# Queue order around the gate product, softmax in PSUM and another turn of the x3 banks in a signature, attention and mixture-of-experts kernel

## The chip, the cores and the metric

The kernel runs on one core of a Trainium2 chip. The metric is the device time of one execution in microseconds (us).

## The reference

128 sequences of 64 steps in 7 channels go through three blocks. The first turns each sequence into running path signatures up to depth 4 and projects them to 128 features, which gives 63 tokens a sequence. The other two are residual blocks:

```python
h = _L0_tok_ref(x, W, b)
h = h + _L0_attn_ref(_layernorm(h), Wq, Wk, Wv)
h = h + _L0_ffn_ref(_layernorm(h), w_gate, w1, w2, w3, w_sg, w_su, w_sd)
...
attn = softmax(scores, axis=1)
return einsum('bqk,bko->bqo', attn, v)
...
scores = xf @ w_gate.T
top_vals, top_idx = top_k(scores, 6)
expert_weights = softmax(top_vals, axis=-1)
x1 = silu(einsum('td,eid->tei', xf, w1))
x3 = einsum('td,eid->tei', xf, w3)
y = einsum('tei,eid->ted', x1 * x3, w2)
routed = einsum('ted,te->td', y, comb)
shared = silu(xf @ w_sg.T) * (xf @ w_su.T) @ w_sd.T
return (routed + shared).reshape(orig_shape)
```

All 64 experts (64 wide each) are computed densely for every token and weighted by `comb`, which is zero for all but six of them. The shared expert is 256 wide.

## The kernel before, in words

**Two stages.** The signature stage runs over the 63 steps and writes the tokens to DRAM (`h_tokens`); it ends at about 473 us. The rest is the feed-forward stage with the attention in it: 16 groups of 8 sequences, 504 tokens a group. Within a group the hidden features are worked through in 34 *pairs* q of 128 features: pairs 0 and 1 are the shared expert, pairs 2 to 33 two experts each. fp32 products are made from a high and a low part, three matmuls for each.

**One pair, by engine.** The order is written out by hand in one `pairs` function per engine, each a list of instructions with semaphore waits:

- TensorE: `up` makes x1 (three matmuls, L1073, L1074, L1083) and x3 (L1079, L1080, L1087) of pair q, then `down` adds pair q-4 to the output (L1112, L1113, L1115). Nine matmuls over 504 columns.
- ScalarE: `silu` of pair q (L612), then `high_part` of pair q-1 (L618), a rounding copy of the product.
- GpSimd: `scale` (L489) multiplies silu by the routing weights of pair q, which a DMA spreads over the partitions (`cbb`, two buffers of four pairs, L361). Pairs 0 and 1 have no scaling. It waits for the product of pair q-2, whose buffer it reuses.
- VectorE: `hidden` (L891), the gate product x3 times the scaled silu, in place in the x3 bank; then `low_part` of pair q-1 (L896), product minus high part.

x1 has two PSUM banks: `x1_hi` of q waits for the silu of q-2. x3 has four: `x3_hi` (L1079) waits for the low part of the last pair in the same bank, as `X3_SLOT` lists them.

**Attention in between.** While group g goes through pairs 7 to 30, the attention and the gate of group g+1 are done in single steps; `RUN` says behind which pair each step stands on its engine. On VectorE the steps of a pair stand between its product and the low part of the pair before. The steps that matter here: `exp` (ScalarE, pair 15), `v` (VectorE, 16: row sums, reciprocal, scaled values), `pe_out` and `h2` (19), `var2`, `rstd2`, `xn2` (20 to 22), the gate matmul, `score`, `top`, `gsub` (25), `taken` and ScalarE's `gexp` (26), `comb` (27), `pe_combT` and `combT` (30). exp and silu are in different tables of ScalarE, so each exp has a table load ahead of it and one behind it. The small matmuls and transposes share one PSUM bank, `pa`; the gate's logits are its first 256 columns, copied to `score` in SBUF, from which `gsub` (L850) makes `ex`, L582 the exponential, L865 to L871 the weights `comb`.

**DMA queue.** SyncE issues all DMAs in order: the `cbb` loads of a group, the load of the next tokens (which waits for `h2`), the store of `combT`, the first `cbb` loads of the next group. The first of these waits for the stored weights and for the scaling of pair 29.

**Group 0** has its attention done ahead of its pairs. Then pairs 0 and 1, the transposes of comb, pairs 2 to 4, a wait for `combT`, 16 matmuls that fill time (`spin`, L1004, into `pa`), then pairs 5 and 6 and the loop:

```python
pairs(0, range(EARLY, LAG + 1), prev=False)
pe.wait_ge(s_ac, AC["combT"])
spin(pa, SPIN["cbb"])
pairs(0, range(LAG + 1, HEAD), prev=False)
```

Of the kernel before, what the change touches and what calls it, by code (L numbers as in the profile page):

```python
# [24 lines left out]
ALU = mybir.AluOpType  # L25
ACT = mybir.ActivationFunctionType
AX_X = mybir.AxisListType.X

P = 128
# [4 lines left out]
NE = 64  # L34
# [11 lines left out]
PT = GB // 2  # L46
TP = 64
GT = GB * T
TT = 2 * T
NQ = 2 + NE // 2  # L50
# [32 lines left out]
def audio_tower(nc, x, tgrid, wt, bias, wq, wk, wvt, wgt, ffw, out):  # L83
# [6 lines left out]
    with ExitStack() as ctx:  # L90
# [3 lines left out]
        def sb(name, shape, dt=F32, scope=ctx):  # L94
            return scope.enter_context(nc.sbuf_tensor(name, shape, dt))
# [18 lines left out]
        steps = sb("steps", [P, T, PK], F32, s1)  # L114
# [32 lines left out]
        v_sb = sb("v_sb", [P, PT, D])  # L147
        h2 = sb("h2", [P, PT, D])
        x2n = sb("x2n", [P, GT])
        ex = sb("ex", [P, PT, NE])  # L150
        h_tok = sb("h_tok", [P, PT, D])
        att = sb("att", [P, PT, P])
        yT = sb("yT", [P, PT, 2, TP])
# [11 lines left out]
        combT = sb("combT", [P, PT // 2, TT])  # L165
        taken = sb("taken", [P, PT, NE + 2])
        top = sb("top", [P, PT, 8])
        mask = sb("mask", [P, PT, NE])
        spare = sb("spare", [P, 4])
        gsum = sb("gsum", [P, PT])  # L170
        grs = sb("grs", [P, PT])
# [339 lines left out]
        def _(act):  # L511
# [47 lines left out]
            def act_step(g, name):  # L559
                if name == "xnT":  # L560
                    act.wait_ge(s_pe, g * 8 + 1)
                    nc.scalar.activation(xnT[:].rearrange("p a b -> p (a b)"), pa[:], ACT.Copy).then_inc(s_ac, 1)
                if name == "pT":
                    act.wait_ge(s_pe, g * 8 + 2)
                    nc.scalar.activation(pT[:].rearrange("p a b -> p (a b)"), pa[:], ACT.Copy).then_inc(s_ac, 1)
                if name == "exp":
                    act.wait_ge(s_dv, g * N_DV + DV["sub"])
                    for b in range(2):
                        v = att[b * TP:(b + 1) * TP, :, b * TP:b * TP + T]
                        nc.scalar.activation(v, v, ACT.Exp).then_inc(s_ac, 1)  # L570
                if name == "x2T":
                    act.wait_ge(s_pe, g * 8 + 6)
                    after(act, s_xlo, g)
                    compact(x2n[:], pa[:]).then_inc(s_ac, 1)
                if name == "score":
                    act.wait_ge(s_pe, g * 8 + 7)
                    nc.scalar.activation(score[0:TT, :, 0:NE],
                                         pa[0:TT, 0:PT * NE].rearrange("p (a e) -> p a e", a=PT),
                                         ACT.Copy).then_inc(s_ac, 1)
                if name == "gexp":  # L580
                    act.wait_ge(s_dv, g * N_DV + DV["gsub"])
                    nc.scalar.activation(ex[0:TT], ex[0:TT], ACT.Exp).then_inc(s_ac, 1)  # L582
                if name == "combT":
                    act.wait_ge(s_pe, g * 8 + 8)
                    after(act, s_comb, 32 * g)
                    nc.scalar.activation(combT[:].rearrange("p a t -> p (a t)"), pa[:, 0:GT // 2], ACT.Copy).then_inc(s_ac, 1)
# [70 lines left out]
        def _(dve):  # L657
# [135 lines left out]
            def normalise(g, src, norm):  # L793
                dve.wait_ge(s_rstd, g * 2 + norm + 1)
                for p in range(PT):
                    ts(xn[:, p, :], src[:, p, :], mv[:, p, 0:1], rstd[:, p:p + 1],
                       ALU.subtract, ALU.mult).then_inc(s_dv, 1)

            def dve_step(g, name):
                base = g * N_DV  # L800
                if name == "var1":
# [44 lines left out]
                if name == "gsub":  # L846

                    dve.wait_ge(s_dv, base + DV["top"])
                    nc.vector.memset(top[0:TT, :, TOPK:8], SENTINEL).then_inc(s_dv, 1)
                    nc.vector.tensor_tensor(ex[0:TT], score[0:TT, :, 0:NE],  # L850
                                            top[0:TT, :, 0:1].to_broadcast([TT, PT, NE]),
                                            ALU.subtract).then_inc(s_dv, 1)
                if name == "taken":
                    wait_apart(dve, s_dv, base + DV["gsub"] - 1, 3)
# [6 lines left out]
                if name == "comb":  # L861
                    dve.wait_ge(s_dv, base + DV["taken"])
                    dve.wait_ge(s_ac, g * 8 + AC["gexp"])
                    k = DV["comb"]
                    nc.vector.tensor_tensor(mask[0:TT], mask[0:TT], ex[0:TT], ALU.mult).then_inc(s_dv, 1)  # L865
                    dve.wait_ge(s_dv, base + k - 3)
                    nc.vector.tensor_reduce(gsum[0:TT], mask[0:TT], AX_X, ALU.add).then_inc(s_dv, 1)
                    dve.wait_ge(s_dv, base + k - 2)
                    nc.vector.reciprocal(grs[0:TT], gsum[0:TT]).then_inc(s_dv, 1)
                    dve.wait_ge(s_dv, base + k - 1)  # L870
                    nc.vector.tensor_tensor(comb[0:TT], mask[0:TT], grs[0:TT].unsqueeze(2).to_broadcast([TT, PT, NE]),  # L871
                                            ALU.mult).then_inc(s_dv, 1)

            NAMES = ("var1", "xn1", "sub", "v", "h2", "var2", "xn2", "top", "gsub", "taken", "comb")
# [5 lines left out]
            def hidden(g, q):  # L880
                n = g * NQ + q
                dve.wait_ge(s_x3, n + 1)

                if q < 2:
                    dve.wait_ge(s_silu, n + 1)
                    factor = sig[:, q % 2, :]
                else:
                    dve.wait_ge(s_sc, g * (NQ - 2) + q - 1)
                    factor = scaled[:, q % 2, :]
                hid = x3_ps[:, X3_SLOT[q], 0:GT]  # L890
                nc.vector.tensor_tensor(hid, hid, factor, ALU.mult).then_inc(s_h, 1)  # L891

            def low_part(g, q):
                dve.wait_ge(s_hi, g * NQ + q + 1)
                k = HID_SLOT[q]
                nc.vector.tensor_tensor(hid_lo[:, k, :], x3_ps[:, X3_SLOT[q], 0:GT], hid_hi[:, k, :].bitcast(F32),  # L896
                                        ALU.subtract).then_inc(s_lo, 1)
# [7 lines left out]

            def pairs(g, qs, attention=False, prev=True):
                for q in qs:
                    hidden(g, q)
                    if attention:
                        for name in NAMES:  # L910
                            if q == RUN[name]:
                                dve_step(g + 1, name)
                    if q >= LO_LAG:
                        low_part(g, q - LO_LAG)
                    elif prev:
                        low_part(g - 1, NQ - LO_LAG + q)
                    if attention and q == NQ - 2:
                        x_low(g + 1)
                    if q == HEAD - 1 and prev:
                        finish(g - 1)  # L920
# [240 lines left out]
HID_SLOTS = 5  # L1161
HID_SLOT = [q % HID_SLOTS for q in range(NQ)]
X3_SLOTS = 4
X3_SLOT = [q % X3_SLOTS for q in range(NQ - 6)] + [0, 1, 2, 0, 1, 2]

HI_LAG, LO_LAG = 1, 1
N_PRE = 10
# [7 lines left out]
for _name, _ops in (("var1", 8), ("xn1", 4), ("sub", 4), ("v", 4), ("h2", 1), ("var2", 8), ("xn2", 4),  # L1175
# [5 lines left out]
AC = {"xnT": 1, "pT": 2, "exp": 4, "x2T": 5, "score": 6, "gexp": 7, "combT": 8}  # L1181

RUN = {"keep": 8, "var1": 7, "rstd1": 8, "xn1": 9, "pe_xnT": 11, "xnT": 11, "pe_pT": 12, "pT": 12,
       "pe_score": 13, "pe_v": 15, "sub": 13, "exp": 15, "v": 16, "pe_out": 19, "h2": 19, "var2": 20,
       "rstd2": 21, "xn2": 22, "pe_x2T": 24, "x2T": 24, "pe_gate": 25, "score": 25, "top": 25, "gsub": 25,
       "taken": 26, "gexp": 26, "comb": 27, "pe_combT": 30, "combT": 30}


# [26 lines left out]
```

## Time and profile before

| | |
|---|---|
| median of 3 runs | 1796.17 us (1795.3 to 1796.34) |
| profiled execution | 1796.19 us |
| its span, first to last instruction | 1794.4 us |
| TensorE busy | 1716.7 us (96%) |
| VectorE busy | 1324.5 us (74%) |
| ScalarE busy | 841.2 us (47%) |
| GpSimd busy | 981.5 us (55%) |
| mean granted TensorE clock | 0.991 |

Matmuls overlap: one of 504 columns is shown with some 0.39 us, but the next starts 0.23 us after it. So the busy share of TensorE hides short waits, and distances from start to start tell more. Group 0 of the feed-forward stage begins at 499.7 us, group 1 at 589.1, group 2 at 668.7, group 15 at 1715.4. All times in rows are in us from the start of the span.

### The profile page before, as it was taken

The numbers are of one execution on the slowest core, as the hardware profiler recorded it, in microseconds if no ns is written. First come the engines' busy times: TensorE is split into PE (matmuls) and PEld (weight loads), VectorE is DVE, ScalarE is ACT, GpSimd is POOL, SyncE is SP. The second block draws the span as 40 slices with busy tenths as digits, with TensorE's granted clock in tenths as the row PEclk, the third lists the DMA queues.
The fourth block names the chain that finished last, engine by engine and source line by source line (L and its number), as shares of the span: only waits on it lengthen the run. The fifth ranks groups of instructions, "written<-read, shape, count | busy, mean of one in ns | idle before, by whom it ended". The sixth has DMA issues, their size and how long they took to land.

```text
span 1794.4 us, 30454 instructions
## 1 busy us (share of the span) xinstructions
PE 1716.7 (96%) x7912; PEld 1400.7 (78%) x7912; DVE 1324.5 (74%) x2983; ACT 841.2 (47%) x1475; POOL 981.5 (55%) x1108
## 2 busy tenths in 40 slices
PE   5999999999989999999999999999999999999998
PEld 4888888888767878787877878787777878787787
DVE  7888888888557676777777686777767677777765
ACT  2111111111045655555656655556656656555654
POOL 5666666655135555555555555555555545455555
PEclk9999999999999999999999999999999999999999
DMA  3001101000044545454544545454544554454453
GB/s 93 28 27 32 33 27 29 27 9 11 13 102 99 124 105 117 101 127 101 121 101 101 121 112 114 97 127 104 117 104 97 121 122 105 102 119 112 104 119 81
DMA packets 104360, 157.16 MB, mean 88 GB/s; under 512 B 11180, under 2 KB 101548, under 8 KB 104336
## 3 DMA queue, kind: packets, MB, share of 16 engines
q1 hardware_dynamic: 104336, 156.87, 37.4%
q8 instruction: 11, 0.18, 0.0%
q14 instruction: 13, 0.11, 0.0%
HBM read 146.49 MB, written 10.32 MB: 87 GB/s over the span
## 4 chain that ended last, share of the span: by engine, by line
PE 63%; issue 18%; DVE 11%; POOL 5%; DMA 1%; ACT 1%; DVEq 0%; POOLq 0%; SPq 0%; ACTq 0%
PE u_ps L940 6%; PE u_ps L942 6%; PE u_ps L941 6%; POOL scaled L489 5%; PE x_ps L1079 4%; PE x_ps L1073 4%; PE x_ps L1083 4%; PE y_ps L1115 4%; PE x_ps L1074 4%; PE y_ps L1113 4%; PE y_ps L1112 4%; PE x_ps L1087 4%; PE x_ps L1080 4%; PE u_ps L962 3%; DVE hid_lo L896 2%
## 5 line engine op out<-in xcount | busy, mean ns | idle before, releaser
L489 POOL TENSOR_TENSOR scaled<-sig,cbb 128x504 f32<-128x504 f32 x512 | 657.3, 1287 | 594.6 <-ACT sig L612 444.6
L891 DVE TENSOR_TENSOR x_ps<-x_ps,scaled 128x504 f32<-128x504 f32 x512 | 351.3, 686 | 338.2 <-POOL scaled L489 335.3
L612 ACT ACTIVATE sig<-x_ps 128x504 f32<-128x504 f32 x544 | 322.1, 592 | 271.8 <-PE x_ps L1083 221.8
L618 ACT ACTIVATE hid_hi<-x_ps 128x504 fp32r<-128x504 f32 x544 | 321.9, 592 | 231.5 <-DVE x_ps L891 211.1
L896 DVE TENSOR_TENSOR hid_lo<-x_ps,hid_hi 128x504 fp32r<-128x504 f32 x544 | 364.3, 670 | 0.6
L1079 PE MATMUL x_ps<-x_hi,w_hi 128*128 128x504 f32 x544 | 219.2, 403 | 48.2 <-DVE hid_lo L896 48.1
L1073 PE MATMUL x_ps<-x_hi,w_hi 128*128 128x504 f32 x544 | 232.2, 427 | 0.0
L1083 PE MATMUL x_ps<-x_lo,w_hi 128*128 128x504 f32 x544 | 215.2, 396 | 0.0
L1074 PE MATMUL x_ps<-x_hi,w_lo 128*128 128x504 f32 x544 | 214.3, 394 | 0.0
L1113 PE MATMUL y_ps<-hid_hi,w_lo 128*128 128x504 f32 x544 | 214.0, 393 | 0.0
L1115 PE MATMUL y_ps<-hid_lo,w_hi 128*128 128x504 f32 x544 | 213.8, 393 | 0.2 <-DVE hid_lo L896 0.2
L1112 PE MATMUL y_ps<-hid_hi,w_hi 128*128 128x504 f32 x544 | 213.8, 393 | 0.0
L1087 PE MATMUL x_ps<-x_lo,w_hi 128*128 128x504 f32 x544 | 213.4, 392 | 0.0
L1080 PE MATMUL x_ps<-x_hi,w_lo 128*128 128x504 f32 x544 | 212.7, 391 | 0.0
L523 ACT ACTIVATE at_hi<-ta_ps 128x512 fp32r<-128x512 f32 x63 | 37.6, 597 | 372.3 <-PE t_ps L951 372.3
L940 PE MATMUL u_ps<-ws_hi,at_hi 128*128 128x512 f32 x504 | 203.4, 404 | 4.7 <-DVE at_xy L728 4.7
L740 DVE SCALAR_TENSOR_TENSOR h_sb<-u_ps,slot,h_sb 128x128 f32<-128x128 f32 x504 | 176.4, 350 | 30.3 <-PE u_ps L962 14.2
L942 PE MATMUL u_ps<-ws_lo,at_hi 128*128 128x512 f32 x504 | 197.7, 392 | 0.0
L941 PE MATMUL u_ps<-ws_hi,at_lo 128*128 128x512 f32 x504 | 197.0, 391 | 0.0
L1079 PEld LDWEIGHTS x_ps<-x_hi,w_hi 128*128 128x128 f32 x544 | 103.6, 190 | 85.6 <-DVE hid_lo L896 65.2
L1073 PEld LDWEIGHTS x_ps<-x_hi,w_hi 128*128 128x128 f32 x544 | 103.9, 191 | 24.5 <-issue 8.4
L1115 PEld LDWEIGHTS y_ps<-hid_lo,w_hi 128*128 128x128 f32 x544 | 103.0, 189 | 23.4 <-DVE hid_lo L896 0.9
(128 smaller groups left out, 2488.4 us busy)
## 6 DMA issues: line engine op xcount, KB each, us to landing
cbb<-routing_weights SPq DMA_DIRECT2D x254, 504.0 KB, 6.4
chunk<-ffw SPq DMA_DIRECT2D x16, 408.0 KB, 3.2
h_tokens<-h_sb SPq DMA_DIRECT2D x63, 64.0 KB, 1.5
out<-y_sb SPq DMA_DIRECT2D x32, 126.0 KB
h_tok<-h_tokens SPq DMA_DIRECT2D x30, 126.0 KB
ws_raw<-wt SPq DMA_DIRECT2D x4, 512.0 KB, 4.9
routing_weights<-combT SPq DMA_DIRECT2D x32, 63.0 KB, 2.1
cbb<-routing_weights SPq DMA_DIRECT2D x8, 126.0 KB, 2.9
```

The costliest lines, as they stand in the source:

```text
L489: nc.gpsimd.tensor_tensor(scaled[:, q % 2, :], sig[:, q % 2, :], cbb[:, k % 2, (q - 2) % BATCH, :], ALU.mult).then_inc(s_sc, 1)
L612: nc.scalar.activation(sig[:, q % 2, :], x1_ps[:, q % 2, 0:GT], ACT.Silu).then_inc(s_silu, 1)
L618: nc.scalar.activation(hid_hi[:, k, :], x3_ps[:, X3_SLOT[q], 0:GT], ACT.Copy).then_inc(s_hi, 1)
L891: nc.vector.tensor_tensor(hid, hid, factor, ALU.mult).then_inc(s_h, 1)
L896: nc.vector.tensor_tensor(hid_lo[:, k, :], x3_ps[:, X3_SLOT[q], 0:GT], hid_hi[:, k, :].bitcast(F32), ALU.subtract).then_inc(s_lo, 1)
L940: nc.tensor.matmul(o, lhs_hi, rhs_hi, start=first, stop=False)
L941: nc.tensor.matmul(o, lhs_lo, rhs_hi, start=False, stop=False)
L942: return nc.tensor.matmul(o, lhs_hi, rhs_lo, start=False, stop=last)
L1073: nc.tensor.matmul(o, w(0, q, w_hi), x_hi[:], start=True, stop=False)
L1079: nc.tensor.matmul(o, w(1, q, w_hi), x_hi[:], start=True, stop=False)
L1083: nc.tensor.matmul(x1_ps[:, q % 2, 0:GT], w(0, q, w_hi), x_lo[:], start=False, stop=True).then_inc(s_x1, 1)
L1115: nc.tensor.matmul(o, w(2, q, w_hi), hid_lo[:, k, :], start=False, stop=q == NQ - 1).then_inc(s_y, 1)
```

## The change

Three things. On VectorE the three parts of a pair (product, steps, low part) keep their order except in two pairs of the stretch with attention: in pair 16, where `v` stands, it is steps, low part, product; in the pair of `comb` it is low part, steps, product. The subtraction, the exponential and the weighting of the gate's softmax read and write the bank `pa` where they used `ex` and `mask` in SBUF; the last product still writes `comb` to SBUF. `X3_SLOT` has its turn of three banks in pairs 0 to 5 where it had it in pairs 28 to 33. And all steps from `pe_out` on stand two pairs earlier.

```diff
-        ex = sb("ex", [P, PT, NE])
+        mask = sb("mask", [P, PT, NE])
...
                 if name == "gexp":
                     act.wait_ge(s_dv, g * N_DV + DV["gsub"])
-                    nc.scalar.activation(ex[0:TT], ex[0:TT], ACT.Exp).then_inc(s_ac, 1)
+                    nc.scalar.activation(pa[0:TT, PT * NE:2 * PT * NE], pa[0:TT, 0:PT * NE], ACT.Exp).then_inc(s_ac, 1)
...
+            logit, weight = (pa[0:TT, k * PT * NE:(k + 1) * PT * NE].rearrange("p (a e) -> p a e", a=PT) for k in range(2))
...
-                    nc.vector.tensor_tensor(ex[0:TT], score[0:TT, :, 0:NE],
-                                            top[0:TT, :, 0:1].to_broadcast([TT, PT, NE]),
+                    nc.vector.tensor_tensor(logit, logit, top[0:TT, :, 0:1].to_broadcast([TT, PT, NE]),
                                             ALU.subtract).then_inc(s_dv, 1)
...
-                    nc.vector.tensor_tensor(mask[0:TT], mask[0:TT], ex[0:TT], ALU.mult).then_inc(s_dv, 1)
+                    nc.vector.tensor_tensor(logit, mask[0:TT], weight, ALU.mult).then_inc(s_dv, 1)
                     dve.wait_ge(s_dv, base + k - 3)
-                    nc.vector.tensor_reduce(gsum[0:TT], mask[0:TT], AX_X, ALU.add).then_inc(s_dv, 1)
+                    nc.vector.tensor_reduce(gsum[0:TT], logit, AX_X, ALU.add).then_inc(s_dv, 1)
...
-                    nc.vector.tensor_tensor(comb[0:TT], mask[0:TT], grs[0:TT].unsqueeze(2).to_broadcast([TT, PT, NE]),
+                    nc.vector.tensor_tensor(comb[0:TT], logit, grs[0:TT].unsqueeze(2).to_broadcast([TT, PT, NE]),
...
                 for q in qs:
-                    hidden(g, q)
-                    if attention:
-                        for name in NAMES:
-                            if q == RUN[name]:
-                                dve_step(g + 1, name)
-                    if q >= LO_LAG:
-                        low_part(g, q - LO_LAG)
-                    elif prev:
-                        low_part(g - 1, NQ - LO_LAG + q)
+                    for part in AHEAD.get(q, ORDERED) if attention else ORDERED:
+                        if part == "product":
+                            hidden(g, q)
+                        elif part == "low" and (q >= LO_LAG or prev):
+                            low_part(g if q >= LO_LAG else g - 1, (q - LO_LAG) % NQ)
+                        elif part == "steps" and attention:
+                            for name in NAMES:
+                                if q == RUN[name]:
+                                    dve_step(g + 1, name)
...
-X3_SLOT = [q % X3_SLOTS for q in range(NQ - 6)] + [0, 1, 2, 0, 1, 2]
+X3_SLOT = [0, 1, 2, 0, 1, 2] + [(q + 3) % X3_SLOTS for q in range(NQ - 6)]
...
-       "pe_score": 13, "pe_v": 15, "sub": 13, "exp": 15, "v": 16, "pe_out": 19, "h2": 19, "var2": 20,
-       "rstd2": 21, "xn2": 22, "pe_x2T": 24, "x2T": 24, "pe_gate": 25, "score": 25, "top": 25, "gsub": 25,
-       "taken": 26, "gexp": 26, "comb": 27, "pe_combT": 30, "combT": 30}
+       "pe_score": 13, "pe_v": 15, "sub": 13, "exp": 15, "v": 16, "pe_out": 17, "h2": 17, "var2": 18,
+       "rstd2": 19, "xn2": 20, "pe_x2T": 22, "x2T": 22, "pe_gate": 23, "score": 23, "top": 23, "gsub": 23,
+       "taken": 24, "gexp": 24, "comb": 25, "pe_combT": 28, "combT": 28}
+
+ORDERED = ("product", "steps", "low")
+AHEAD = {RUN["v"]: ("steps", "low", "product"), RUN["comb"]: ("low", "steps", "product")}
```

## Rows read from the trace of the kernel before

**Rows 1.** Waits of TensorE, 530 to 1720 us: total, times, longest.
```profile
PE x_ps L1079 <- DVE hid_lo L896: 44.7, 30, 2.1
```
**Rows 2.** Windows, groups 1 and 2: length, engines' busy us, PEclk, DMA share, GB/s.
```profile
589.10:668.70 79.60, 76.63 (x355) 62.46 (x354) 58.60 (x127) 48.06 (x83) 43.27 (x37) 1.00 0.48 109
668.70:749.80 81.10, 78.12 (x355) 63.77 (x354) 58.76 (x127) 48.10 (x83) 43.48 (x37) 0.98 0.49 112
```
**Rows 3.** Timeline of TensorE in group 2: start, length, instruction, [idle before].
```profile
711.15 0.39 PE L1083 MATMUL x_ps<-x_lo,w_hi 128*128 128x504 f32 x1
712.43 0.49 PE L1079 MATMUL x_ps<-x_hi,w_hi 128*128 128x504 f32 x1 [0.89 <-DVE hid_lo L896]
...
737.11 0.39 PE L1083 MATMUL x_ps<-x_lo,w_hi 128*128 128x504 f32 x1
739.58 0.50 PE L1079 MATMUL x_ps<-x_hi,w_hi 128*128 128x504 f32 x1 [2.09 <-DVE hid_lo L896]
...
741.30 0.62 PE L1115 MATMUL y_ps<-hid_lo,w_hi 128*128 128x504 f32 x1
```
**Rows 4.** Windows, the stretch behind the second gap.
```profile
741.00:743.00 2.00, 2.00 (x8) 1.54 (x7) 1.12 (x3) 1.20 (x3) 1.28 (x1) 0.50 0.00 0
```
**Rows 5.** Timeline of VectorE in group 2, pair 16.
```profile
709.41 0.69 DVE L891 TENSOR_TENSOR x_ps<-x_ps,scaled 128x504 f32<-128x504 f32 x1 [3.59 <-POOL scaled L489]
710.01 0.84 DVE L824 TENSOR_REDUCE sm<-att 64x4 f32<-64x252 f32 x2
...
711.70 0.67 DVE L896 TENSOR_TENSOR hid_lo<-x_ps,hid_hi 128x504 fp32r<-128x504 f32 x1
```
**Rows 6.** Timeline of ScalarE in group 2, pairs 15 and 16.
```profile
705.26 0.85 ACT L570 ACTIVATE att<-att 64x252 f32<-64x252 f32 x2
...
707.42 0.59 ACT L612 ACTIVATE sig<-x_ps 128x504 f32<-128x504 f32 x1
707.91 0.58 ACT L618 ACTIVATE hid_hi<-x_ps 128x504 fp32r<-128x504 f32 x1
```
**Rows 7.** Timeline of VectorE in group 2, pair 27.
```profile
735.54 0.69 DVE L891 TENSOR_TENSOR x_ps<-x_ps,scaled 128x504 f32<-128x504 f32 x1 [0.85 <-POOL scaled L489]
736.14 0.89 DVE L865 TENSOR_TENSOR mask<-mask,ex 126x256 f32<-126x256 f32 x1
...
738.86 0.67 DVE L896 TENSOR_TENSOR hid_lo<-x_ps,hid_hi 128x504 fp32r<-128x504 f32 x1
```
**Rows 8.** Timeline of ScalarE in group 2: the high part of pair 26.
```profile
734.02 0.59 ACT L618 ACTIVATE hid_hi<-x_ps 128x504 fp32r<-128x504 f32 x1
```
**Rows 9.** Three lines of VectorE: ns min/median/max, first and last start.
```profile
L850 DVE TENSOR_TENSOR ex<-score,top x16: 414/1476/1493, 501.0 to 1695.7; 126x256 f32<-126x256 f32 x16
...
L871 DVE TENSOR_TENSOR comb<-mask,grs x16: 424/1213/1228, 503.8 to 1703.3; 126x256 f32<-126x256 f32 x16
...
L817 DVE TENSOR_TENSOR att<-pa,mx x32: 411/419/425, 488.0 to 1667.1; 64x252 f32<-64x252 f32 x32
```
**Rows 10.** Timelines in group 2: VectorE's low part of pair 1, TensorE's x3 of pair 4.
```profile
675.91 0.67 DVE L896 TENSOR_TENSOR hid_lo<-x_ps,hid_hi 128x504 fp32r<-128x504 f32 x1
...
677.07 0.39 PE L1079 MATMUL x_ps<-x_hi,w_hi 128*128 128x504 f32 x1
```
**Rows 11.** Timeline of TensorE in group 0, pairs 4, 5, 9 and 11.
```profile
508.00 0.40 PE L1079 MATMUL x_ps<-x_hi,w_hi 128*128 128x504 f32 x1
...
509.38 3.82 PE L1004 MATMUL pa<-w_hi 128*128 128x512 f32 x16
...
515.39 0.49 PE L1079 MATMUL x_ps<-x_hi,w_hi 128*128 128x504 f32 x1 [1.51 <-DVE hid_lo L896]
...
525.81 0.49 PE L1079 MATMUL x_ps<-x_hi,w_hi 128*128 128x504 f32 x1 [1.94 <-DVE hid_lo L896]
...
532.47 0.66 PE L1022 MATMUL pa<-ident,xn 128*128 128x128 f32 x4 [0.62 <-DVE xn L784]
```
**Rows 12.** DMA issues on the page: count, KB each, median us to landing.
```profile
cbb<-routing_weights SPq DMA_DIRECT2D x254, 504.0 KB, 6.4
```

More of the change, by code:

```diff
@@ L167, in audio_tower @@
         top = sb("top", [P, PT, 8])
-        mask = sb("mask", [P, PT, NE])
         spare = sb("spare", [P, 4])
```

## The prediction

> **What bounds the kernel now.** I first read the waits of TensorE over the stretch with attention [rows 1]: one kind of wait is left, 44.7 us in 30 cases, the gate's x3 matmul of a pair waiting for VectorE's low part (hid_lo) of an earlier pair. That is two waits in each of 15 groups. Elsewhere matmuls start 0.23 us apart, and a pair of nine takes 2.05 us. So TensorE sets the end, and only these waits can be won. Second, the windows by group [rows 2]: of the 14 groups after group 0 six last 79.6 us at a granted clock of 1.00 and eight last about 81.1 us at 0.98, so something costs 1.5 us more in some of them. Third, TensorE's timeline of group 2 [rows 3]. At the first place x3 of pair 19 starts 1.28 us after the matmul before it instead of 0.23: 1.05 us lost. At the second, x3 of pair 30 starts 2.47 us after its predecessor: 2.24 us lost. After that second gap matmuls take 0.62 instead of 0.39 us for a while, and the granted clock of 741 to 743 us is 0.50, which is the 1.2 GHz level of the two [rows 3, 4]. That is the 1.5 us of the slower groups; group 0 has the same half-speed stretch, so it counts for nine groups.
>
> Why is the low part late? First place [rows 5, 6]: ScalarE's attention exp ends at 706.11, then loads the other table, and pair 16's silu starts only at 707.42. GpSimd cannot scale, so VectorE's product of pair 16 starts only at 709.41, after 3.59 us of idling, and the v step (1.69 us, 710.01 to 711.70) and the low part of pair 15 are queued behind it, though the exp was long done. Second place [rows 7, 8]: the same after the gate's exp. The product of pair 27 at 735.54 waited for its scaling; the comb step follows, 2.72 us long (736.14 to 738.86); only then the low part of pair 26, for which x3 of pair 30 waits, since its bank is that of pair 26.
>
> **The change, part by part.**
> 1. Pair 16: v, low part of 15, then product. v can start at 706.12 and gives VectorE back at 707.81. The high part of 15 ends at 707.91 + 0.59 = 708.50 [rows 6], so the low part runs 708.50 to 709.17. The product at 709.41 is not delayed. x3 of 19 is due at 711.15 + 0.23 = 711.38: 2.2 us of room. Gain: 1.05 us a group.
> 2. TensorE's output product moves from pair 19 to 17, and all that follows two pairs earlier. The eight matmuls, their number and length, are the same. They now need v by 708.65 (the end of pair 17 on TensorE) and v is ready by about 707.8: 0.8 us of room. Without part 1 this would have been a new wait of some 3 us (v ends at 711.70). Moving costs nothing. GpSimd's two small rstd operations go from pair 21 to 19, before the scaling of pair 20 instead of 22, with the same neighbours. On SyncE's queue the load of the next tokens, which waits for h2, and the store of combT come about 4 us earlier, and the routing loads queued behind them can only start earlier.
> 3. The gate's softmax in PSUM. The subtraction takes 0.41 us in group 0, where GpSimd idles, and 1.48 us in the median; the last product 0.42 and 1.21 us [rows 9]. Both read two operands in SBUF while GpSimd scales. Forms that read PSUM next to SBUF take 0.42 us at equal size with GpSimd at work (the subtraction of the attention, [rows 9]). I take 0.42 for each: the subtraction gives back 1.05, comb shrinks from 2.72 to 1.47 us. The bounds are 0 and these gains. ScalarE's exp I leave at its length; its bound is a tenth of a us either way, in front of a table load, where room is 0.4.
> Against this part speaks the Trainium skill (VectorE: DVE Perf Modes, section on the TRN2 errata), whose table gives an instruction with a PSUM source 62 VectorE cycles more of fixed time; as an estimate that is 0.26 us over the four instructions. By the row above the PSUM form is not longer than the 0.42 us of an SBUF one, so the trace disagrees, and the sum does without it.
> 4. Pair 25 (27 of before): low part, comb, product. In the times of group 2 of before: the high part starts at 734.02 and is done at 734.6 [rows 8]; low part 734.65, comb 735.25 to 736.7, product of 27 at 736.7 instead of 735.54. So x3 of 30, due at 737.11 + 0.23 = 737.34, finds its bank free 2 us ago: 2.24 us won. What is late next: the product is 1.2 us later, so its high part goes to 737.4 and its low part to 738.05 to 738.7; the next x3 in that bank is due at 739.4, 0.7 us of room. ScalarE, in order, starts the silu two pairs on at 737.9, ends it at 738.5, and x1 of pair 31 wants that bank at 738.7: 0.2 us of room, plus 0.25 because the transposes of comb now stand ahead. This is the tightest place. If part 3 gave nothing, comb would take 2.72 and both rooms would be overrun by 0.6 to 1 us.
> 5. The x3 banks: three in turn moved from pairs 28 to 33 to pairs 0 to 5. In the steady groups x3 of pair 4 now needs the low part of pair 1, which ended at 676.58, against a start at 677.07 [rows 10]: 0.5 us of room, so nothing. Pairs 31 to 33 gain room that they did not need.
> 6. The same banks at the start of group 0 cost something. There x3 of pair 4 ran at 508.00, then came 16 filling matmuls (509.38 on) that cover the first routing DMA, and x3 of pair 5 waited till 515.39 for the low part of pair 1, which is behind the product that the DMA releases [rows 11]. Now pair 4 itself waits till 515.4, and its x3 (0.68), the three down matmuls (0.68), the filling (3.66) and pair 5's x1 (0.68) come after: x3 of 5 at 521.1, 5.7 us late. Given back: the wait at 525.81 (2.1 us with the matmul's own start, for the next routing DMA, whose time doesn't hang on TensorE) and the one at 532.47 (0.8). Net 2.8 us. TensorE idles for 7.4 us ahead of this, so I add one half-speed stretch at the 1.5 us of [rows 2]: 4.3. Bounds: 2.8 with no such stretch, and 7.2 with one and nothing given back.
>
> **Sum.** 15 x (1.05 + 2.24) = 49.4; the half-speed stretches 9 x 1.45 = 13.1; less 4.3: 58.2 us. The profiled execution took 1796.2 us (span 1794.4), equal to the median of the runs, 1796.17. 1796.2 - 58.2 = 1738.0.
>
> **Rivals.**
> - Small waits stay in the second place (12%). For it: 0.2 us of room at x1 of pair 31 (29 after), by inferred latencies. Against: group 15 and the stretches between the waits run at 2.05 us a pair with the same chain. At 0.5 to 1 us in 15 groups that is 8 to 15 us: 1746 to 1753. The Trainium skill's fixed time for PSUM sources (same page and section) would use up the 0.2 and lead here.
> - Only the first wait goes (7%): comb in PSUM is no shorter, or the low part of 24 is not ready, and the second gap keeps its size and half-speed stretch. Then 15.8 less 4.3 is won: 1785.
> - Slower (5%): the three banks at a group's start. x3 of 4 waits for the low part of 1, behind the product of 2, behind its scaling, behind the group's first routing load. It decides from 0.5 us of lateness on, and costs more than the gain only from 58 / 15 + 0.5 = 4.4 us. The load waits for the scaling of pair 29, six pairs or 12.3 us ahead of its use, and lands in 6.4 us [rows 12], so 5.9 us remain. With 5 us lost in each of 15 groups: 1738 + 75 = 1813.
> - Nothing changes (2%): the compiler's order or an unseen wait on the same engines holds the groups at 79.6 us.
>
> **How the numbers follow.** The forecast case has 74%, its own range 1731 (the start costs 2.8, and each group gives 0.35 us more, since small delays after each wait go too) to 1745 (the start costs 7.2, and 0.3 us a group less). Widened over the first rival, 1731 to 1756 leaves out the 14% of the others and a little. Faster by over 0.2% (3.6 us, about what a measurement of this kernel can tell): 0.93; within: 0.02; slower: 0.05.
>
> **What would show it.** Right: all groups at about 76.3 us at clock 1.00; no wait of x3 for hid_lo beyond group 0; gsub's and comb's products at 0.42 us in all 16 cases; in group 0 a gap of about 7 us ahead of the x3 of pair 4, with the fill behind it, and none at pair 9. Wrong: groups of 77 us and more with x1 waiting for ScalarE's silu (the first rival); a wait of x3 ahead of the transposes of comb (the second); a gap in the first five pairs of each group (the third). If the gap of group 0 were missing, or the fill stood ahead of it, part 6 is wrong.

## The result

The changed kernel takes **1735.94 us** (median of four runs, 1735.43 to 1736.45), the kernel before 1795.89 beside it (1795.3 to 1796.34): a ratio of 0.9666, with a 95% interval of 0.9650 to 0.9683. The forecast was 58.2 us less; 60 us came. The profiled execution took 1735.43 us, with a span of 1733.5 us.

### The profile page after: what moved, and what is told of

Read it like the earlier page. It is cut to its first block, busy times and chain, and to the rows that moved or that the text cites. A ratio compares the mean times of both kernels' runs of the same rounds, so it can differ in the third digit from the quotient of the medians.

```text
span 1733.5 us, 30454 instructions
## 1 busy us (share of the span) xinstructions
PE 1695.0 (98%) x7912; PEld 1394.4 (80%) x7912; DVE 1296.2 (75%) x2983; ACT 839.9 (48%) x1475; POOL 984.9 (57%) x1108
## 4 chain that ended last, share of the span: by engine, by line
PE 96%; DVE 2%; DMA 1%; issue 1%; ACT 0%; SPq 0%; POOL 0%; POOLq 0%; DVEq 0%
PE x_ps L1073 7%; PE x_ps L1079 7%; PE y_ps L1113 7%; PE y_ps L1112 7%; PE x_ps L1087 7%; PE x_ps L1083 7%; PE y_ps L1115 7%; PE x_ps L1074 7%; PE x_ps L1080 7%; PE u_ps L940 7%; PE u_ps L942 7%; PE u_ps L941 6%; PE u_ps L962 3%; PE pa L1017 2%; PE ta_ps L949 2%; PE pa L1022 1%
## 5 line engine op out<-in xcount | busy, mean ns | idle before, releaser
L1073 PE MATMUL x_ps<-x_hi,w_hi 128*128 128x504 f32 x544 | 229.6, 422 | 1.7
L1079 PE MATMUL x_ps<-x_hi,w_hi 128*128 128x504 f32 x544 | 213.5, 393 | 7.2 <-DVE hid_lo L896 7.2
```

Source lines behind the costliest of these rows:

```text
L1073: nc.tensor.matmul(o, w(0, q, w_hi), x_hi[:], start=True, stop=False)
L1079: nc.tensor.matmul(o, w(1, q, w_hi), x_hi[:], start=True, stop=False)
```

## The profile after

Of the profile's page, part 1 and the costliest group that still has a wait. TensorE was what bounded the kernel, and it is now busy nearly all the time:

```profile
PE 1695.0 (98%) x7912; PEld 1394.4 (80%) x7912; DVE 1296.2 (75%) x2983; ACT 839.9 (48%) x1475; POOL 984.9 (57%) x1108
...
L1079 PE MATMUL x_ps<-x_hi,w_hi 128*128 128x504 f32 x544 | 213.5, 393 | 7.2 <-DVE hid_lo L896 7.2
```

The waits of TensorE over the whole second stage (total us, count, mean us). Where [rows 1] had 30 waits of x3 for the low part, 44.7 us, one is left, and it is a new one:

```profile
PE x_ps L1079 <- DVE hid_lo L896: 7.2, 1, 7.2
```

The windows by group: the stretch and its length, then busy time and count of PE, PEld, DVE, ACT and POOL, the granted clock, DMA share and GB/s. First group 0, then group 1:

```profile
499.70:588.40 88.70, 81.37 (x369) 66.38 (x368) 57.89 (x144) 49.04 (x85) 43.43 (x36) 0.96 0.46 111
...
588.40:664.50 76.10, 76.00 (x354) 62.72 (x354) 56.75 (x127) 47.90 (x83) 43.57 (x36) 1.00 0.50 116
```

Groups 1 to 14, which lasted 79.6 or 81.1 us [rows 2], now all last 76.15, at a clock of 1.00, and TensorE is idle for 0.1 us of each. From x1 of pair 0 to the next such x1, groups 1 to 14 save 60.2 us together; group 0 went from 89.41 to 88.65 and saves 0.76. There the new wait stands. TensorE's timeline of group 0 (start, us, engine, line, instruction, in brackets the idle time before it and what ended it):

```profile
515.38 0.79 PE L1079 MATMUL x_ps<-x_hi,w_hi 128*128 128x504 f32 x1 [7.18 <-DVE hid_lo L896]
...
518.07 4.40 PE L1004 MATMUL pa<-w_hi 128*128 128x512 f32 x16
...
522.31 0.39 PE L1073 MATMUL x_ps<-x_hi,w_hi 128*128 128x504 f32 x1
```

The x3 of pair 4 waits for the low part of pair 1, then the fill runs behind it, as part 6 said. The windows of the same place show the half-speed level (granted clock 0.50, 1.2 of 2.4 GHz) for some 4 us after the gap:

```profile
515.00:517.00 2.00, 1.62 (x4) 1.35 (x5) 1.60 (x3) 1.45 (x3) 1.39 (x2) 0.50 0.86 240
517.00:519.00 2.00, 2.00 (x7) 1.54 (x6) 1.27 (x2) 0.00 (x0) 0.21 (x1) 0.50 0.79 207
```

In the steady groups, VectorE's timeline of group 2 at pair 16, where [rows 5] had the product ahead of v:

```profile
703.00 0.69 DVE L831 TENSOR_TENSOR v_sb<-pa,rs 128x512 f32<-128x512 f32 x1
...
704.29 0.68 DVE L896 TENSOR_TENSOR hid_lo<-x_ps,hid_hi 128x504 fp32r<-128x504 f32 x1 [0.59 <-ACT hid_hi L617]
705.17 0.69 DVE L891 TENSOR_TENSOR x_ps<-x_ps,scaled 128x504 f32<-128x504 f32 x1 [0.20 <-POOL scaled L488]
```

v comes first, and it ends (703.69) before TensorE's output product wants it, which starts in turn, 0.23 us behind the last down matmul:

```profile
704.17 0.39 PE L1115 MATMUL y_ps<-hid_lo,w_hi 128*128 128x504 f32 x1
704.40 1.05 PE L1017 MATMUL pa<-v_sb,att 128*128 128x128 f32 x8
```

At pair 25, in the same view of VectorE, the low part is ahead, and the comb step runs from 725.68 to 727.22, 1.54 us where [rows 7] had 2.72:

```profile
725.08 0.68 DVE L896 TENSOR_TENSOR hid_lo<-x_ps,hid_hi 128x504 fp32r<-128x504 f32 x1 [0.63 <-ACT hid_hi L617]
725.68 0.42 DVE L865 TENSOR_TENSOR pa<-mask,pa 126x256 f32<-126x256 f32 x1
...
726.80 0.42 DVE L871 TENSOR_TENSOR comb<-pa,grs 126x256 f32<-126x256 f32 x1
727.15 1.27 DVE L891 TENSOR_TENSOR x_ps<-x_ps,scaled 128x504 f32<-128x504 f32 x2
```

The softmax's instructions over all groups (least, median and most ns, then first and last start). Against [rows 9] (1.48 and 1.21 us) the two products are short in every case:

```profile
L851 DVE TENSOR_TENSOR pa<-pa,top x16: 421/421/421, 501.0 to 1634.5; 126x256 f32<-126x256 f32 x16
...
L871 DVE TENSOR_TENSOR comb<-pa,grs x16: 424/424/425, 503.9 to 1640.6; 126x256 f32<-126x256 f32 x16
```

The prediction's tightest place, x1 of pair 29 behind ScalarE's silu of pair 27, has the room that it was given (0.2 us and 0.25 for the transposes of comb): the silu ends at 728.94 and x1 starts at 729.36, 0.42 us later. ScalarE's silu and TensorE's x1 in group 2:

```profile
728.35 0.59 ACT L611 ACTIVATE sig<-x_ps 128x504 f32<-128x504 f32 x1
```

```profile
729.36 0.47 PE L1073 MATMUL x_ps<-x_hi,w_hi 128*128 128x504 f32 x1
```

The last place is one that the prediction did not have: the turn from group 1 to group 2. TensorE, then ScalarE:

```profile
664.02 0.38 PE L1115 MATMUL y_ps<-hid_lo,w_hi 128*128 128x504 f32 x1
664.52 0.49 PE L1073 MATMUL x_ps<-x_hi,w_hi 128*128 128x504 f32 x1
```

```profile
663.14 0.60 ACT L617 ACTIVATE hid_hi<-x_ps 128x504 fp32r<-128x504 f32 x1
663.76 0.63 ACT L601 ACTIVATE x_hi<-x2n 128x504 fp32r<-128x504 f32 x1
```

The next group's x_hi stands behind the high part of pair 32 in ScalarE's order, so x1 of pair 0 starts 0.50 us after the matmul before it instead of 0.23: about 0.27 us a group.

## The experiments

Ten kernels ran, in three batches; the kernel before ran beside each, at 1795.0 (e1 to e4), 1794.7 (e5 to e8) and 1795.3 us (e9, e10). Times are medians, intervals those of the ratio to the kernel before. "Before" and "after" say which kernel an edit was made on. My theory was the prediction's: two waits won at 1.05 and 2.24 us, and half-speed stretches that the second one causes. The rival was that one part does most of it, or that a part which I had at nothing carries the others.

### e1: the order at v alone

On before. Pair 16 puts v and the low part ahead of the product, nothing else is changed:

```diff
+ORDERED = ("product", "steps", "low")
+AHEAD = {RUN["v"]: ("steps", "low", "product")}
```

(with the loop of the change in `pairs`, and all of `RUN`, banks and softmax as before).

> The kernel before with one edit: in pair 16 v, low part, product. Theory (part 1 stands alone): x3 of pair 19 waits no more, 15 x 1.05 = 15.8 us less, the second wait and its half-speed stretches stay as they are, 1780. Rival A (the two waits share their cause, so that VectorE's earlier release also shortens the second): 1770 or less. Rival B (the time saved ahead is lost again at the second wait, which then grows from 2.2 to 3.3 us): 1796.

Measured: **1767.87 us**, 0.9846 (0.9829 to 0.9862), 27 us less than before and 12 less than expected. Pair 19 went from 4.02 to 2.86 us, as expected. The second gap stayed whole, in TensorE's timeline of group 2:

```profile
735.70 0.50 PE L1079 MATMUL x_ps<-x_hi,w_hi 128*128 128x504 f32 x1 [2.11 <-DVE hid_lo L896]
```

The number is that of Rival A (1770 or less), but not for its reason, as this gap did not get shorter. In groups 1 to 14 nothing runs at half speed behind it; each is like this one in the windows:

```profile
587.60:666.00 78.40, 76.32 (x356) 62.53 (x355) 58.99 (x127) 48.06 (x83) 43.25 (x37) 1.00 0.50 113
```

In the profiled executions (1767.7 against 1796.2) 28.5 us went: 15 x 1.16 is 17.4, and the half-speed stretches of the eight slower groups are 8 x 1.45, 11.6. Group 0 keeps its stretch (granted clock 0.50 from 577.5 to 579 us, behind its gap at pair 30). So the same 2.1 us gap is followed by a stretch in nine of 15 groups when there is a 0.9 us gap 26 us ahead of it [rows 3], and in one of 15 without. That the second gap brings the stretch, as the prediction has it, is not right as it stands. That the missing first gap is what keeps it away is not shown either: the edit also changed how long a group is, and so the times between the gaps.

### e9: the order at comb alone

On before, as e1 but with `AHEAD = {RUN["comb"]: ("low", "steps", "product")}`.

> The kernel before with one edit: in pair 27 low part, comb, product. Theory: the 2.2 us wait of pair 30 goes and with it the half-speed stretches (33.6 + 13), but the low parts behind comb are late and with the banks of before x3 of pair 31 waits for that of pair 28, 1.0 to 1.4 us, and x_hi is 0.6 us late as with the unmoved steps: 1795 - 46.6 + 15 x (1.6 to 2.0) = 1772 to 1778. Rival (the order alone is enough, banks and earlier steps buy nothing): 1749. What the trace should tell besides: whether a 1.05 us gap in pair 19 without the long one still goes with half-speed stretches.

Measured: **1785.43 us**, 0.9947 (0.9932 to 0.9962): less gain than either theory gave. The second gap moved more than it shrank, one pair on:

```profile
739.28 0.49 PE L1079 MATMUL x_ps<-x_hi,w_hi 128*128 128x504 f32 x1 [1.69 <-DVE hid_lo L896]
```

```profile
PE x_ps L1079 <- DVE hid_lo L896: 40.4, 31, 1.7
```

The timeline is of group 2, the wait is from TensorE's waits over all groups. Pair 31 shares its bank with pair 28 in the old turn, and the low part of 28 is what x3 of 31 waits for. The late product of 27 holds up ScalarE (2.78 us idle ahead of its high part) and the silus behind it, GpSimd's scaling of pair 29 with them, and the low part of 28 stands behind the product of 29, which starts at 737.95 after 1.15 us of waiting for that scaling. Five of 15 groups had the half-speed stretch (groups 2, 5, 8, 10 and 12 last 80.7 to 80.9 us, the others after group 0 79.2 to 79.3). So this order is worth little while the banks turn as they did.

### e5 and e6: the change without one of its two orders

On after, each takes one entry out of `AHEAD`.

```diff
-AHEAD = {RUN["v"]: ("steps", "low", "product"), RUN["comb"]: ("low", "steps", "product")}
+AHEAD = {RUN["v"]: ("steps", "low", "product")}
```

> The changed kernel with product, comb, low part in pair 25, the order of before, its softmax in PSUM and its steps two pairs earlier. Theory: the low part of pair 24 goes behind a comb step of 1.5 us and ends at 64.3 us of the group where x3 of pair 28 is due at 63.4: a wait of 1.0 us a group, 1736 + 15 = 1751. Rival (PSUM has made the step short enough, the order is not needed): 1736.

e5 measured: **1750.52 us**, 0.9756 (0.9739 to 0.9772), as expected. Groups last 77.18 us, and x3 of pair 28 waits again for the low part, but for 0.75 us where it was 2.09 [rows 3], as the comb step is 1.2 us shorter:

```profile
730.50 0.50 PE L1079 MATMUL x_ps<-x_hi,w_hi 128*128 128x504 f32 x1 [0.75 <-DVE hid_lo L896]
```

```diff
-AHEAD = {RUN["v"]: ("steps", "low", "product"), RUN["comb"]: ("low", "steps", "product")}
+AHEAD = {RUN["comb"]: ("low", "steps", "product")}
```

> The changed kernel with product, v, low part in pair 16, the order of before, while the output product stands in pair 17. Theory: v is ready 3.1 us after TensorE asks for it, 15 x 3.1 = 46 us more and up to 15 half-speed stretches of 1.5 us: 1782 to 1804. Rival (the 0.9 us won in pair 19 stays won and the gap is only that of before, moved): 1752.

e6 measured: **1798.25 us** (10 runs), 1.0019 (1.0009 to 1.0029), all of the gain gone, and 3.6 us more. The early output product of TensorE now waits for v. This is the "new wait of some 3 us" of part 2, in the timeline of group 2 and in the waits:

```profile
712.56 0.39 PE L1115 MATMUL y_ps<-hid_lo,w_hi 128*128 128x504 f32 x1
715.98 1.16 PE L1017 MATMUL pa<-v_sb,att 128*128 128x128 f32 x8 [3.03 <-DVE v_sb L831]
```

```profile
PE pa L1017 <- DVE v_sb L831: 45.4, 15, 3.0
```

Groups alternate between 81.0 us, with a half-speed stretch, and 79.5 without one (7 of 15 have it), in the windows:

```profile
591.90:672.90 81.00, 77.86 (x354) 63.80 (x355) 56.78 (x127) 47.76 (x83) 43.44 (x36) 0.98 0.49 110
672.90:752.40 79.50, 76.35 (x355) 62.71 (x355) 56.75 (x127) 47.90 (x83) 43.48 (x36) 1.00 0.48 113
```

The earlier output product needs the order at v: with the move and without the order, TensorE waits 3 us.

### e2: the old turn of the banks

On after:

```diff
-X3_SLOT = [0, 1, 2, 0, 1, 2] + [(q + 3) % X3_SLOTS for q in range(NQ - 6)]
+X3_SLOT = [q % X3_SLOTS for q in range(NQ - 6)] + [0, 1, 2, 0, 1, 2]
```

> The changed kernel with the x3 banks of before (three in turn in pairs 28 to 33). By the prediction (pairs 31 to 33 did not need the room, and the new banks cost 4.3 us in group 0): 1736 - 4.3 = 1731.7. Rival, from the trace of the changed kernel, where the low part of pair 28 ends 0.85 us after x3 of pair 31 has started: with a bank shared by 28 and 31 that x3 waits about 0.9 us in each of 15 groups, 1736 - 4.3 + 13.5 = 1745.

Measured: **1746.31 us**, 0.9726 (0.9710 to 0.9742), 10.4 more than after. Group 0 is 3.0 us shorter (85.65): its start, up to x1 of pair 12, is 4.0 us shorter, so the new turn does cost there about what part 6 said, and its pair 31 is 1.0 us longer. Every other group is 1.0 us longer too (77.16), at pair 31, in TensorE's timeline of group 2 and VectorE's:

```profile
733.42 0.49 PE L1079 MATMUL x_ps<-x_hi,w_hi 128*128 128x504 f32 x1 [0.74 <-DVE hid_lo L896]
```

```profile
732.69 0.67 DVE L896 TENSOR_TENSOR hid_lo<-x_ps,hid_hi 128x504 fp32r<-128x504 f32 x1
```

With three banks x3 of 31 needs the low part of 28, and with four that of 27. In after, that low part of 28 ends 0.85 us behind the start of x3 of 31 (group 4: 887.39 against 886.54). So the room that the prediction called not needed was needed, and the turn of the banks wins 15 x 1.0 us and costs 4.0.

### e3 and e10: the softmax in SBUF

e3 is after with the softmax of before (`ex` and `mask` in SBUF, no `logit`, `weight`):

```diff
-nc.vector.tensor_tensor(logit, logit, top[0:TT, :, 0:1]...
+nc.vector.tensor_tensor(ex[0:TT], score[0:TT, :, 0:NE], top[0:TT, :, 0:1]...
...
-nc.vector.tensor_tensor(logit, mask[0:TT], weight, ALU.mult)
+nc.vector.tensor_tensor(mask[0:TT], mask[0:TT], ex[0:TT], ALU.mult)
```

> The changed kernel with the gate's softmax back in SBUF (ex, mask). Theory: the subtraction and the last product take 1.2 to 1.5 us again while GpSimd scales, the comb step 2.7 instead of 1.5, the product of pair 25 comes 1.25 us later, and the rooms behind it are overrun by 0.6 to 1 us a group: x1 of pair 29 waits for ScalarE's silu of 27 or x3 for a low part; 1736 + 9 to 15 = 1745 to 1751. Rival A (the rooms were larger than inferred, PSUM buys nothing): 1736. Rival B (in the new order VectorE's SBUF operands no longer meet GpSimd's scaling, so they take 0.42): 1736, with 0.42 in the rows.

Measured: **1736.64 us**, 0.9675 (0.9658 to 0.9691), no different from after. The instructions are long again where two operands come from SBUF, but less so than [rows 9] had it (the same view as for after above):

```profile
L851 DVE TENSOR_TENSOR ex<-score,top x16: 412/1476/1486, 500.9 to 1634.9; 126x256 f32<-126x256 f32 x16
...
L871 DVE TENSOR_TENSOR comb<-mask,grs x16: 424/732/739, 503.8 to 1641.2; 126x256 f32<-126x256 f32 x16
```

The Trainium skill (SBUF — State Buffer, section "Who interferes with whom") has it that a VectorE instruction with two SBUF inputs contends with a GpSimd instruction that reads SBUF, and that one with at most one SBUF input, outside the 2-port perf modes, doesn't. The traces agree: 0.42 us in all 16 cases in PSUM, and up to 1.48 in SBUF. How long the loser takes hangs on where it starts. VectorE's and GpSimd's timelines of group 2:

```profile
725.72 0.54 DVE L865 TENSOR_TENSOR mask<-mask,ex 126x256 f32<-126x256 f32 x1
...
726.96 0.73 DVE L871 TENSOR_TENSOR comb<-mask,grs 126x256 f32<-126x256 f32 x1
```

```profile
724.69 2.72 POOL L489 TENSOR_TENSOR scaled<-sig,cbb 128x504 f32<-128x504 f32 x2 [2.83 <-ACT sig L612]
```

The second scaling ends at 727.41 and comb's last product 0.28 us later. In before the same product began at 737.73, the scaling beside it ended at 738.65, and the product took 1.21 us, which is 0.92 and 0.29. So its length is what is left of the scaling, and some 0.28 us. This holds for all three instructions with two SBUF operands (the subtraction and the two products) in each of the 15 groups in which GpSimd scales beside them, in before as in e3: they end 0.28 or 0.29 us behind the scaling that runs when they start. In the new order less of the scaling is left: comb takes 1.97 us (725.72 to 727.69), and not the 2.72 from which part 4 worked. That is 0.43 us more than in after, and the room at x1 of pair 29 is 0.42. The silu of pair 27 and that x1, in group 2:

```profile
728.81 0.59 ACT L612 ACTIVATE sig<-x_ps 128x504 f32<-128x504 f32 x1
```

```profile
729.45 0.49 PE L1073 MATMUL x_ps<-x_hi,w_hi 128*128 128x504 f32 x1
```

The x1 now starts 0.05 us behind the end of the silu, so it just waits for it: the first rival's chain begins here, and pair 28 is 0.11 us longer. The groups last 76.19 us, 0.04 more than after, since the later wait at x_hi covers most of it. e10 takes that wait away: it is e8 (below) with the same softmax in SBUF.

> The fastest kernel so far (fill ahead of pair 4, x_hi ahead of the high part) with the gate's softmax in SBUF. Theory: with the softmax in SBUF pairs 28 and 29 were 0.14 us longer and pair 33 gave 0.09 of it back, because x_hi was what pair 0 waited for. That wait is gone, so the whole 0.14 counts: 15 x 0.14 = 2.1 us more, 1727.1. Rival (PSUM buys nothing at all): 1725.0.

Measured: **1726.81 us** (5 runs), 0.9618 (0.9605 to 0.9631), where e8 had 0.9616 (0.9600 to 0.9632). The group in the windows is 0.1 us longer than that of e8:

```profile
584.60:660.50 75.90, 75.90 (x356) 62.70 (x355) 58.67 (x127) 47.63 (x83) 43.68 (x37) 1.00 0.51 118
```

15 x 0.14 us is 2 us: so much shows in the traces (groups of 75.94 against 75.80), and the ratios can't tell it from nothing. PSUM takes 1.3 us of VectorE's busy time from each group (57.35 against 58.67), and nine tenths of that bought no time.

### e7: the steps not moved

On after, `RUN` of before; the orders, banks and PSUM stay.

```diff
-       "pe_score": 13, "pe_v": 15, "sub": 13, "exp": 15, "v": 16, "pe_out": 17, "h2": 17, "var2": 18,
+       "pe_score": 13, "pe_v": 15, "sub": 13, "exp": 15, "v": 16, "pe_out": 19, "h2": 19, "var2": 20,
...
```

> The changed kernel with all steps from the output product on where they stood before, two pairs later. Theory: the late silus and low parts behind comb have two pairs less in which to catch up, so the high part of pair 32 and with it the rounding copy x_hi of the next group come 0.6 us later, and pair 0 starts that much later: 1736 + 9 = 1745. Rival (the move was free and bought nothing): 1736.

Measured: **1755.75 us** (1753.81 to 1759.27), 0.9782 (0.9765 to 0.9798): 19.8 more than after, twice what was expected. The waits of TensorE and GpSimd over groups 2 to 15:

```profile
POOL scaled L488 <- DMA cbb<-routing_weights: 86.5, 13, 7.5
...
PE x_ps L1079 <- DVE hid_lo L896: 10.1, 12, 1.5
...
PE x_ps L1073 <- ACT x_hi L601: 9.7, 14, 0.7
```

Two things cost. The wait at x_hi grows to 0.7 us (the expected part). And a chain that after has not: the store of combT is issued two pairs later, the group's first routing load behind it, and GpSimd waits for that, so that the product of pair 2, the low part of pair 1 behind it, and x3 of pair 4 are all late. TensorE at pair 4 of group 2, and SyncE's queue ahead of that group, whose first x1 starts at 667.54:

```profile
676.70 0.50 PE L1079 MATMUL x_ps<-x_hi,w_hi 128*128 128x504 f32 x1 [0.69 <-DVE hid_lo L896]
```

```profile
662.48 1.36 SPq L349 DMA_DIRECT2D routing_weights<-combT  x2
```

In after that store is issued 8.6 us ahead of the group's first x1 instead of 5.1 (in before it was 6.0, with x3 of pair 4 in a bank of another turn):

```profile
655.96 1.37 SPq L349 DMA_DIRECT2D routing_weights<-combT  x2
```

and GpSimd has no wait for a DMA there. This is the chain of the prediction's third rival, link by link, at 1.1 us a group on average instead of its 5. The move of the steps is what kept it away.

### e4 and e8: the start of group 0 and the turn between groups

e4 is after with the fill ahead of pair 4, and 31 matmuls instead of 16, so that it covers the wait:

```diff
-            pairs(0, range(EARLY, LAG + 1), prev=False)
+            pairs(0, range(EARLY, LAG), prev=False)
             pe.wait_ge(s_ac, AC["combT"])
             spin(pa, SPIN["cbb"])
-            pairs(0, range(LAG + 1, HEAD), prev=False)
+            pairs(0, range(LAG, HEAD), prev=False)
...
-        "pe_combT": 7, "cbb": 16}
+        "pe_combT": 7, "cbb": 31}
```

> The changed kernel with the filling matmuls of group 0 ahead of pair 4 instead of behind it, 31 instead of 16 of them. Theory: the 7.2 us gap ahead of x3 of pair 4 is filled, no half-speed stretch follows, and the fill no longer stands behind the gap: x3 of pair 5 at 517.4 instead of 523.0; what is late next is the second routing DMA, to which pair 9 waits up to 0.5 us. 1736 - 4.3 = 1731.7. Rival (the second routing DMA sets the end of group 0 anyway): less than 2 us won, 1734 or more.

Measured: **1730.49 us**, 0.9638 (0.9622 to 0.9654), 5.4 less than after. Group 0 is 3.3 us shorter and stays at full clock; timeline and window:

```profile
507.75 7.20 PE L1004 MATMUL pa<-w_hi 128*128 128x512 f32 x31
515.77 0.50 PE L1079 MATMUL x_ps<-x_hi,w_hi 128*128 128x504 f32 x1
```

```profile
500.00:585.50 85.50, 83.78 (x385) 67.69 (x384) 57.81 (x144) 48.70 (x85) 43.34 (x36) 1.00 0.48 114
```

x1 of pair 5 comes 5.4 us earlier in its group: by part 6's sum 3.7 us of that are the fill that no longer stands behind the gap, and the rest is the half-speed stretch. The waits at pairs 9 and 11, which before had too [rows 11], take 2.2 us back. So a better start of group 0 is worth 3.3 us by the trace and 5.4 by the medians, where part 6 has 4.3. Leaving the fill out altogether was not tried, so what filling the gap gives beyond moving the fill is by this sum only. e8 adds to this that ScalarE makes x_hi ahead of the high part at pair 33:

```diff
                     silu(g, q)
+                    if attention and q == NQ - 1:
+                        x_high(g + 1)
                     if q >= HI_LAG:
                         high_part(g, q - HI_LAG)
                     elif prev:
                         high_part(g - 1, NQ - HI_LAG + q)
-                    if attention and q == NQ - 1:
-                        x_high(g + 1)
```

> The kernel with the fill ahead of pair 4, and on ScalarE the copy x_hi of the next group ahead of the high part of pair 32 instead of behind it. Theory: pair 33 lasts 3.00 us in the changed kernel and 2.74 in the clean groups of before, because x1 of pair 0 waits for x_hi, which stands behind that high part; ahead of it, it ends some 0.5 us earlier and the 0.25 us go: 1730.5 - 3.8 = 1726.7. Rival A (x_hi is bound by the last x3 that reads the buffer, not by the queue): 1730.5. Rival B (the high part, now later, is missed by x3 of the next pairs): 1730.5 or more.

Measured: **1724.99 us** (1724.87 to 1726.12), 0.9616 (0.9600 to 0.9632). It beats both kernels: by the medians 11 us less than after, 69.7 less than before. A group is 0.36 us shorter than in e4, where 0.25 was expected: pair 33 gives 0.27 and pair 0 of the next group 0.09. x_hi is ready early and x1 of the next group follows in 0.23 us, in the timelines of ScalarE and TensorE at the turn into group 2, and TensorE is busy for all of the group:

```profile
658.00 0.63 ACT L601 ACTIVATE x_hi<-x2n 128x504 fp32r<-128x504 f32 x1
658.53 0.57 ACT L617 ACTIVATE hid_hi<-x_ps 128x504 fp32r<-128x504 f32 x1
```

```profile
659.15 0.39 PE L1073 MATMUL x_ps<-x_hi,w_hi 128*128 128x504 f32 x1
```

```profile
659.10:734.90 75.80, 75.80 (x355) 62.71 (x355) 57.35 (x127) 47.75 (x84) 43.41 (x37) 1.00 0.51 118
```

## Why the prediction was right, and where its steps were not

**The size.** 58.2 us was forecast and 60 measured. By parts, from the traces: groups 1 to 14 saved 60.2 us against 57.7 by the forecast's terms. The 0.18 us a group that are over come out so: pair 19 gave 1.16 us and pair 30 2.38 (priced at 1.05 and 2.24), small delays at pairs 31 and 32 went with the waits and gave 0.19, and the turn between groups took 0.25 back (pair 33, 2.75 to 3.00 us in groups without a half-speed stretch).

1. **Pair 16** (part 1): right. v is back in time, the low part too, the product is not late; pair 19 gives 1.16 us, where 1.05 were forecast.
2. **The output product earlier** (part 2): the new wait of 3 us without part 1 is e6's 3.03. "Moving costs nothing" is right as well, and "can only start earlier" is what the queue shows. What the step missed is that the move *earns* something: without it 19.8 us are lost (e7). It was costed against what before has, and not against what the other parts do to the slack on which the unmoved steps lean.
3. **Softmax in PSUM** (part 3): the durations were right, 0.42 in all 16 cases. No fixed time for the PSUM source showed: comb's last product took 424 ns from PSUM, and 424 from SBUF in group 0, where GpSimd idles (e3). The Trainium skill (VectorE: DVE Perf Modes, section on the TRN2 errata) gives a PSUM source 62 VectorE cycles more; the trace disagrees. What the prediction made of the durations was not right. Part 4's "both rooms would be overrun by 0.6 to 1 us" without it is contradicted by e3 and e10, at 0.04 and 0.14 us a group. The step that failed is taking the 1.21 us of an instruction, and so a comb step of 2.72, into another order: its length was set by what was left of GpSimd's scaling where it started, and that changed with the order, to 0.73 and a step of 1.97. The room of 0.2 and 0.25 us that it was set against was right (0.42), so the kind of the effect was right too, x1 of 29 waiting for the silu of 27, at 0.1 us instead of 0.6 to 1.
4. **Pair 25** (part 4): the wait is gone and nothing is late next, but by itself the order won only 9.9 us (e9). That it pays in full hangs on part 5.
5. **The banks** (part 5): nothing lost in the steady groups at pair 4, right. "Pairs 31 to 33 gain room that they did not need" is wrong: pair 31 needs it, at 1.0 us a group (e2). The prediction gave the next x3 in the product's bank as due at 739.4 with 0.7 us of room, and did not ask which pair shares that bank in the old turn; there it is 31 with 28, one pair earlier than with four banks in turn (32 with 28).
6. **Group 0** (part 6): the gap of 7.18 us, the fill behind it and the half-speed stretch all came. x1 of pair 12 is 4.15 us later in its group than before, against 4.3 forecast. The half-speed stretch cost about 1.9 us (x1 of pair 5 at 522.31, where 520.4 would follow from the gap alone) and not 1.5.
7. **The half-speed stretches.** The term (9 x 1.45 us) is right, since they are all gone. The reason given, the second gap by itself, is wrong: e1 keeps that gap in all 15 groups and has a stretch in group 0 alone, and e9 and e6 have gaps of other sizes with 5 and 7 stretches in 15. What decides in which group one comes is not settled by these runs.

**The effects don't add.** Alone on before, the order at v is worth 27.1 us and that at comb 9.9; with banks, moves and PSUM the whole is worth 60. Taken out of after, the order at v costs 62.3 us, the moved steps 19.8, the order at comb 14.6, the banks 10.4 and PSUM 0.7 (not to be told from nothing). Each wait that goes brings the next one near: with any of the other four parts taken out, a wait is back (e5, e6, e7, e2), and in three of these it is one that before did not have.

**The rivals.** Small waits at pair 29 didn't come: the silu of 27 ends 0.42 us ahead of x1 of 29, and only the 0.43 us longer comb step of e3 uses that up. So the rival was 0.4 us away. "Only the first wait goes" is nearly what e1 is, by its edit, but e1 is 17 us faster than its 1785: 4.3 of them because e1 keeps the old banks and so does not pay at the start of group 0, the rest since eight half-speed stretches went too. The slower case didn't come either, though e7 shows that its chain is real. With the store 3.5 us later x3 of pair 4 is 1.1 us late, so the room in after is some 2.4 us (an estimate from these two) and not 5.9: it was worked out from the scaling that the load waits for, while the issue waits for the stored weights too.

## What to carry to other kernels

When an engine's order is changed to free one buffer earlier, follow each buffer that the postponed instruction holds to its next user, in the turn that the banks really take, before calling any rotation spare; and take the duration of an instruction that contends with another engine from its new place, not from its old one. Move the producers of a DMA together with the order they feed: whether a transfer is early enough is set by what its issue waits for. Where TensorE must wait for a transfer anyway, put filling matmuls ahead of the wait, enough to cover it, and not behind it (5.4 us here, by the medians), and look at what stands ahead of the first operand of the next loop round (5.5 us here, between e4 and e8).

## What the runs showed of the hardware that was not expected

- A TensorE gap of 2.1 us is followed by a stretch at half clock in some rounds of the same loop and not in others: in nine of 15 groups with a gap of 0.9 us ahead of it in each (before), in one of 15 without it (e1). A single gap of 3.0 us was followed by one in seven of 15 (e6), gaps of 0.9 and 1.7 us in five of 15 (e9). The 7.2 us gap of group 0 was followed by one. After full cover by filling matmuls (e4) there is none.
- A VectorE instruction of one size (126x256) with two SBUF operands took from 0.42 to 1.48 us: where a GpSimd scaling ran when it started, it ended 0.28 or 0.29 us behind that scaling (all 45 cases of before, all 45 of e3). GpSimd pays too: the two scalings shown for e3 took 2.72 us, and in after the two in the same place 2.55. The scaling of pair 26, which in e3 starts while such an instruction runs, is the longer one (1.48 us in the median, against 1.29).
